# Layer 1 of tiles 4 to 7 with tokens on partitions

### What is the reference?

```python
xn = layernorm(x)
# layer 1: attention over the 16 heads g of the same token
qkv = (xn @ W_qkv + b_qkv).reshape(B, S, 16, 48)
q, k, v = qkv[..., :16], qkv[..., 16:32], qkv[..., 32:]
scores = einsum('bshd,bsgd->bshg', q, k) / 4
context = einsum('bshg,bsgd->bshd', softmax(scores), v)
x = x + (context.reshape(B, S, 256) @ W_out + b_out) + tree(xn)
# layer 2
xn = layernorm(x)
x = x + causal_attention(xn) + experts(xn)
```

### What was edited?

Tiles 0 to 3 go through layer 1 as before. For tiles 4 to 7 the projections now come out with tokens on partitions (`qkv1`), and both products among the heads are made elementwise in float32: for each tile 4 pieces of 128x(4x16x16) for the scores (`dot0`) and 4 for the context (`mix0`), each followed by a sum over the last axis on VectorE. Three of four products are VectorE's, the fourth GpSimd's. Softmax is by token, its sums are divided out in `even0`, and the context is turned by TensorE (`cturn0`). The stores and loads of these tiles' projections, values and contexts in DRAM are gone. The projection and the scores of tile 4 stand ahead of the slots; of the list that follows (`by_token`), the first 45% stands among the slots of tiles 0 to 3, the rest among the experts. The diff is cut to its core; left out are the buffers' places, the counting of semaphores in the new order (`nth`), and the biases of queries and keys as a row.

```diff
-NCH = TB // CH
+NCH = OWN // CH
...
-    chunk = i // CH + (2 if i % CH else 1)
-    odd, even = ((i % CH == p) * (chunk < NCH) for p in (1, 0))
-    tiles, sides = range(CH * chunk, CH * (chunk + 1)), (2 * chunk, 2 * chunk + 1)
+    sides = (2, 3) if i == 0 else ()
...
+def project(j):
+    return [(e, 0, j) for e in ("norm0", "turn0", "low0", "qkv1", "vg0", "tree0")]
+def dots(j):
+    return [("dot0", 0, Q4 * j + m) for m in range(Q4)]
+def by_token(j):
+    of = lambda *kinds: [(e, 0, j) for e in kinds]
+    more = j + 1 < TB
+    nxt, ahead = project(j + 1) if more else [], dots(j + 1) if more else []
+    mix = [("mix0", 0, Q4 * j + m) for m in range(Q4)]
+    order = of("soft0") + nxt[:2] + mix[:1] + nxt[2:4] + mix[1:2] + of("leafT0") + mix[2:3] + of("llow0") + nxt[4:] + mix[3:]
+    order += of("even0", "cturn0", "ctx0") + ahead[:1] + of("clow0", "out0") + ahead[1:2] + of("add0", "stats1") + ahead[2:3]
+    return order + of("norm1", "turn1") + ahead[3:] + of("low1")
...
+BY_TOKEN_FIRST, BY_TOKEN_ALONE = 5, 45
...
-    for i in range(OWN + 2):
-        alone += slot(i) + ([("wload0", 0, 0)], [], [("wload", 0, 0)], [("wload", 0, 1)], [], [])[i]
-        if i >= WW:
-            n = i - WW
-            alone += [("wload", 0, n + 1)] * (n > 0) + [("WH", 0, n), ("WL", 0, n)]
-    alone.insert(alone.index(("exp0", 0, Q4)), ("weights0", 0, 3))
-    rest = [e for i in range(OWN + 2, TB + 3) for event in slot(i)
-            for e in [event] + [None] * (3 if i > TB and event[0] in ("ctx0", "clow0", "add0", "norm1", "turn1") else 0)]
-    cut = rest.index(("low1", 0, OWN - 1)) + 7
-    alone += rest[:cut] + [("logits", 0, 0)]
-    beside = rest[cut:]
+    alone += project(OWN) + dots(OWN)
+    own = []
+    for i in range(OWN + 3):
+        own += slot(i) + ([("wload0", 0, 0)], [], [("wload", 0, 1)], [("wload", 0, 0)],
+                          [("WH", 0, 0), ("WL", 0, 0)], [("wload", 0, 2), ("WH", 0, 1), ("WL", 0, 1)],
+                          [("wload", 0, 3), ("WH", 0, 2), ("WL", 0, 2)])[i]
+    own.insert(own.index(("exp0", 0, Q4)), ("weights0", 0, 3))
+    tokens = [e for j in range(OWN, TB) for e in by_token(j)]
+    cut = len(tokens) * BY_TOKEN_ALONE // 100
+    first_slot = len(slot(0)) + 1
+    alone += spread(own[:first_slot], tokens[:BY_TOKEN_FIRST]) + spread(own[first_slot:], tokens[BY_TOKEN_FIRST:cut])
+    for j in range(TB):
+        if ("tree0", 0, j) in alone:
+            alone.remove(("tree0", 0, j))
+            alone.insert(alone.index(("vg0", 0, j)) + 1, ("tree0", 0, j))
+    alone.append(("logits", 0, 0))
     experts, end = expert_order(), 5
     lead = find_max(1)[:LEAD]
-    beside = spread(beside + keys_order() + find_max(0), experts[:-end]) + spread(lead, experts[-end:])
+    beside = spread(tokens[cut:] + keys_order() + find_max(0), experts[:-end]) + spread(lead, experts[-end:])
...
+        def products(eng, n, mix):
+            j, m = divmod(n, Q4)
+            i, heads = other(j), slice(Q4 * m, Q4 * m + Q4)
+            shape = [P, Q4, H, DK]
+            if mix:
+                a, b = S1[i][:, heads, :].unsqueeze(2).to_broadcast(shape), V1[i].unsqueeze(1).to_broadcast(shape)
+            else:
+                a, b = QK1[i][:, 0, heads, :].unsqueeze(2).to_broadcast(shape), QK1[i][:, 1, :, :].unsqueeze(1).to_broadcast(shape)
+            return eng.tensor_tensor(prod(j)[2 if m == POOL_PIECE else m % 2], a, b, ALU.mult)
...
+                elif kind in ("dot0", "mix0") and n % Q4 == 0:
+                    i = other(n // Q4)
+                    mix = kind == "mix0"
+                    if mix:
+                        pool.wait_ge(s["probs_ready"], i + 1)
+                        pool.wait_ge(s["v0_ready"], nth("vg0", n // Q4) + 1)
+                    else:
+                        pool.wait_ge(s["qk1_evac"], i + 1)
+                    if i == 0 and not mix:
+                        pool.wait_ge(s["bias_ready"], 16)
+                    elif i == 2 and not mix:
+                        pool.wait_ge(s["e0_scored"], Q4 * CH)
+                    else:
+                        pool.wait_ge(s["summed"], PIECES * i + Q4 * mix)
+                    products(G, n + POOL_PIECE, mix).then_inc(s["pprod_ready"], 1)
...
+                elif kind in ("dot0", "mix0"):
+                    j, m = divmod(n, Q4)
+                    i, mix = other(j), kind == "mix0"
+                    at, made = PIECES * i + Q4 * mix, 2 * POOL_PIECE * i + POOL_PIECE * mix
+                    def multiply(piece):
+                        products(V, Q4 * j + piece, mix).then_inc(s["prod_ready"], 1)
+                    def add_up(piece):
+                        if piece == POOL_PIECE:
+                            dve.wait_ge(s["pprod_ready"], 2 * i + mix + 1)
+                        else:
+                            dve.wait_ge(s["prod_ready"], made + piece + 1)
+                        heads = slice(Q4 * piece, Q4 * piece + Q4)
+                        to = QK1[i][:, 0, heads, :] if mix else S1[i][:, heads, :]
+                        V.tensor_reduce(to, prod(j)[2 if piece == POOL_PIECE else piece % 2], AX.X, ALU.add).then_inc(s["summed"], 1)
+                    if m == 0:
+                        if mix:
+                            dve.wait_ge(s["probs_ready"], i + 1)
+                            dve.wait_ge(s["v0_ready"], nth("vg0", j) + 1)
+                            V.tensor_reduce(sum_s[:, i % 2, :], S1[i], AX.X, ALU.add).then_inc(s["sums_ready"], 1)
+                        else:
+                            dve.wait_ge(s["qk1_evac"], i + 1)
+                            if i == 0:
+                                dve.wait_ge(s["bias_ready"], 16)
+                            elif i == 2:
+                                dve.wait_ge(s["e0_scored"], Q4 * CH)
+                        multiply(0)
+                        multiply(1)
+                    elif m == 1:
+                        if mix:
+                            dve.wait_ge(s["sums_ready"], i + 1)
+                            step.did(V.reciprocal(sum_s[:, i % 2, :], sum_s[:, i % 2, :]))
+                        add_up(0)
+                        dve.wait_ge(s["summed"], at + 1)
+                        multiply(2)
+                    elif m == 2:
+                        add_up(1)
+                        add_up(2)
+                    else:
+                        add_up(3)
+                elif kind == "soft0":
+                    i = other(n)
+                    dve.wait_ge(s["summed"], PIECES * i + Q4)
+                    step.did(V.tensor_reduce(top_s[:, :], S1[i], AX.X, ALU.max))
+                    V.tensor_tensor(S1[i], S1[i], top_s[:, :].unsqueeze(2).to_broadcast([P, H, H]), ALU.subtract).then_inc(s["shift_ready"], 1)
+                elif kind == "even0":
+                    i = other(n)
+                    dve.wait_ge(s["summed"], PIECES * (i + 1))
+                    by_head = lambda a: a.rearrange("p (c b) d -> p c b d", c=KD)
+                    to = QK1[i][:, 1, :, :].rearrange("p h d -> p (h d)").rearrange("p (d b c) -> p c b d", b=H // KD, c=KD)
+                    V.tensor_tensor(to, by_head(QK1[i][:, 0, :, :]),
+                                    by_head(sum_s[:, i % 2, :].unsqueeze(2).to_broadcast([P, H, DK])), ALU.mult).then_inc(s["ctx_ready"], 1)
...
+                elif kind == "qkv1":
+                    i = other(n)
+                    act.wait_ge(s["qkv1_done"], i + 1)
+                    if i == 2:
+                        act.wait_ge(s["e0_scored"], Q4 * CH)
+                    A.copy(QK1[i].rearrange("p s (c b) d -> p (s c) b d", c=KD),
+                           PS[:, BANK[event], :].rearrange("p (a d b) -> p a b d", d=DK, b=H // KD)).then_inc(s["qk1_evac"], 1)
+                elif kind == "soft0":
+                    i = other(n)
+                    act.wait_ge(s["shift_ready"], i + 1)
+                    A.activation(S1[i], S1[i], ACT.Exp, scale=SCALE).then_inc(s["probs_ready"], 1)
...
+                elif kind == "ctx0" and n >= OWN:
+                    act.wait_ge(s["ctxT0_done"], other(n) + 1)
+                    if n == OWN:
+                        act.wait_ge(s["partsq_stored"], 16 * NCH)
+                        act.wait_ge(s["partsk_stored"], 16 * NCH)
+                    else:
+                        act.wait_ge(s["out_done"], nth("out0", n - 1) + 1)
+                    A.copy(clo[:, 0, 0:KD, :], in_blocks(PS[:, BANK["cturn0", 0, n], 0:D])).then_inc(s["cxhigh_ready"], 1)
...
+                elif kind == "qkv1":
+                    pe.wait_ge(s["xlow_ready"], n + 1)
+                    if n == OWN:
+                        pe.wait_ge(s["bias_ready"], 16)
+                    bias(PS[:, BANK[event], :], BQK, 2 * D)
+                    three(PS[:, BANK[event], :], lambda a, k: xb[:, 1, a, k, tokens(n)],
+                          lambda z, k: w0_r[:, z, k, 0:2 * D], False).then_inc(s["qkv1_done"], 1)
+                elif kind == "cturn0":
```

(145 more changed lines are left out.)

63 lines of the change are left out of this document (32 added, 31 removed), and 1 row of the table LAST_READ.

### Where does the old version spend its time?

How to read it: one execution, slowest core, us unless ns; L and a number is a source line. 1 busy time by engine, 2 the same in 40 slices (tenths; PEclk the granted TensorE clock), 3 DMA queues, 4 the chain that set the end, 5 groups by cost and what they waited for, 6 DMA issues and landing times.

```text
span 372.6 us, 6132 instructions; the slowest of 8 cores (365.3 to 372.6 us)
## 1 busy us (share of the span) xinstructions
PE 295.3 (79%) x2228; PEld 223.0 (60%) x2228; DVE 222.2 (60%) x466; ACT 170.8 (46%) x322; POOL 116.8 (31%) x207
## 2 busy tenths in 40 slices
PE   1354690978297639999999999998988889898984
PEld 0353690968296629878887888955654344444353
DVE  4173380677269636475388598489675858676023
ACT  3051162475057415164554466324135647565760
POOL 4043144005433571447166663335350000000000
PEclk9995696698889857899999999999999989999996
DMA  8548898759886999305253436980006700000001
GB/s 154 103 90 179 141 111 192 174 100 117 200 159 143 153 203 213 69 6 141 73 124 114 113 106 193 184 270 30 0 0 125 149 2 4 0 2 0 2 2 56
DMA packets 81408, 39.09 MB, mean 105 GB/s; under 512 B 58037, under 2 KB 76090, under 8 KB 80994
## 3 DMA queue, kind: packets, MB, share of 16 engines
q1 hardware_dynamic: 78850, 34.99, 46.2%
q10 hardware_dynamic: 2304, 3.67, 4.1%
q0 software_dynamic: 224, 0.03, 0.1%
HBM read 29.32 MB, written 9.22 MB: 103 GB/s over the span
## 4 chain that ended last, share of the span: by engine, by line
PE 51%; DVE 14%; DMA 13%; issue 8%; SPq 6%; ACT 6%; POOL 1%; ACTq 1%; POOLq 0%
PE PS L1114 25%; DMA scr_qk<-piece 6%; PE PS L1313 5%; PE PS L1276 4%; PE PS L1300 4%; DVE nmp L903 3%; PE PS L1172 3%; DMA piece<-scr_qk 3%; DVE piece L733 2%; DMA piece<-scr_c 2%; SPq L524 2%; DMA piece<-in_b_o 2%; SPq L543 2%; PE PS L1191 2%; ACT piece L959 1%
## 5 line engine op out<-in xcount | busy, mean ns | idle before, releaser
L1114 PE MATMUL PS<-xb,piece 128*128 128x512 f32 (+1 forms) x336 | 81.0, 389 | 7.8 <-DVE xb L733 7.5
L903 DVE TENSOR_REDUCE nmp<-PS 128x1 f32<-128x512 f32 (+1 forms) x96 | 53.5, 596 | 27.6 <-PE PS L1279 25.1
L1114 PEld LDWEIGHTS PS<-xb,piece 128*128 128x128 f32 x336 | 59.3, 207 | 17.9 <-DVE xb L733 7.9
L1094 ACT ACTIVATE piece<-PS 128x1024 f32<-128x1024 f32 (+3 forms) x64 | 42.5, 706 | 19.6 <-PE PS L1303 11.1
L1114 PE MATMUL PS<-piece,piece 128*128 128x512 f32 (+1 forms) x216 | 44.9, 351 | 0.0
L1172 PE MATMUL PS<-piece,piece 104*128 104x128 bf16 x128 | 16.8, 296 | 31.6 <-DMA piece<-scr_qk 22.0
L832 DVE TENSOR_REDUCE nm<-PS 128x4 f32<-128x512 f32 x32 | 20.0, 684 | 34.6 <-PE PS L1172 34.6
L720 POOL TENSOR_TENSOR piece<-piece,piece 128x512 fp32r<-128x512 f32 x20 | 30.1, 1505 | 32.9 <-ACT piece L1060 32.9
L1114 PEld LDWEIGHTS PS<-piece,piece 128*128 128x128 f32 x216 | 34.3, 191 | 4.8
L1172 PEld LDWEIGHTS PS<-piece,piece 104*128 104x128 bf16 x128 | 14.0, 121 | 33.2 <-issue 24.8
L1276 PE MATMUL PS<-piece,piece 103*128 103x512 bf16 (+1 forms) x96 | 31.7, 356 | 1.7 <-DVE nmp L903 1.5
(11 more groups left out here) (150 smaller groups left out, 527.2 us busy)
## 6 DMA issues: line engine op xcount, KB each, us to landing
scr_qk<-piece SPq DMA_DIRECT2D x8, 384.0 KB, 7.0
piece<-scr_qk SPq DMA_DIRECT2D x16, 192.0 KB, 3.9
piece<-in_w_gate SPq DMA_DIRECT2D x10, 256.0 KB, 3.9
piece<-in_w_up SPq DMA_DIRECT2D x10, 256.0 KB, 4.3
piece<-in_w_down SPq DMA_DIRECT2D x10, 256.0 KB, 4.8
piece<-scr_qk SPq DMA_DIRECT2D x16, 128.0 KB, 4.1
piece<-scr_v SPq DMA_DIRECT2D x8, 256.0 KB, 3.9
piece<-scr_cmb ACTq DMA_DIRECT2D x8, 256.0 KB, 3.5
```

Source lines behind the costliest of these rows:

```text
L903: V.tensor_reduce(nmp[:, hh, i, part:part + 1], PS[:, BANK[event], 0:a_width(i, part)], AX.X, ALU.max).then_inc(s["a_maxed"], 1)
L1094: A.activation(PT[n % 2][:, 2 * p:2 * p + 2, 0:w], PS[:, 2 * p:2 * p + 2, 0:w], ACT.Exp, scale=SCALE).then_inc(s["p_ready"], 1)
L1114: last = M.matmul(to, left(a, k), right(z, k), start=start and n == 0, stop=stop and n + 1 == len(passes))
```

### How long did it take before?

| what | value |
|---|---|
| time, median of 3 runs | 373.65 us (372.87 to 374.4) |
| the profiled execution, its own time | 374.37 us |
| its span on the slowest core | 372.6 us |
| PE busy | 295.3 us (79%) |
| DVE busy | 222.2 us (60%) |
| ACT busy | 170.8 us (46%) |
| POOL busy | 116.8 us (31%) |
| chain of waits, largest shares | PE 51%; DVE 14%; DMA 13%; issue 8% |
| DMA | 39.09 MB, 58037 of 81408 packets under 512 B |

### Faster or slower?

Change in run time: +10.1%.

The changed kernel took 411.4 us (median of 4 runs, 410.05 to 413.03) where the kernel before took 373.5 us: a ratio of 1.101, with an interval of 1.097 to 1.106. The profiled execution took 411.85 us with a span of 409.9 us. The forecast was 357 us, faster.

A forecast was written before the change was run, and what follows sets the result against it. DRAM round trips were taken to pace the first stage and TensorE to bound the experts' stage, with VectorE nearly as full; 373.7 - 30 (first stage) + 13 (engines waiting for each other) = 357 us, range 343 to 373.

The forecast's parts named there:

- the DMA path: Layer 1 of tiles 0 to 3: stores of chunks 2 and 3, 7.9 + 9.1 = 17 us, leave the chain.
- 30 us off the first stage: Up to the router at 161 us: stores, loads and head products leave, less tile 4 and part of 5; 30 us gained.
- fits into the idle time of the first stage: Layer 1 of tiles 0 to 3: takes 45% of VectorE's net 46 us of new work in idle time.
- 13 us more in the experts' stage: Router to layer 2's attention: VectorE about 122 us beside TensorE's nearly 125; 13 us added for waiting on each other.
- the prediction had 34: VectorE in the experts' stage: 42 us from the other 2.2 tiles, less some 8 us that go.
- the price of a product: VectorE's products among the heads of tiles 4 to 7: a piece of 1024 elements costs 1.23 us.
- GpSimd's quarter: Products of tiles 4 to 7: VectorE was charged only 6 products and 8 sums a tile, 17 us.
- The other side: Both stages: VectorE's pieces delay short operations; first stage gives only 10 us, experts' grows 18, for 382 us; slower 0.18.

### Why was the prediction wrong?

The change costs 38 us because of the elementwise products and sums among the heads of tiles 4 to 7, most of them on VectorE. With all of them cut from 1024 elements to 64, and every instruction, wait and place in the order kept, the kernel took 374.7 us, the time of the kernel before (ratio 1.0015, interval 0.998 to 1.005), in place of 411.4 us.

**What it said of the DMA path was right.** It expected the stores of two chunks to leave the chain, and they did (DMA 13% of the chain before, 3% after). What this was worth, the rest of the change took back.

**The step that failed first: 30 us off the first stage.** It held that 45% of VectorE's new work "fits into the idle time of the first stage". The router's logits, which end the first stage, came at 148.4 us, where they had come at 147.8. The busy share said there was room (between 40 and 148 us VectorE worked 62 us before and 81 us after, of 108), but the idle time of an in-order engine is not free for the taking: short steps for which TensorE waits stand behind the pieces or hang on them. Between 40 and 148 us TensorE waited in the kernel before for the old path's loads (us in total, times, longest):

```profile
PE PS L1172 <- DMA piece<-scr_qk: 22.0, 4, 7.9
```

In the changed kernel these waits are gone, and in their place stand waits for steps of VectorE:

```profile
PE PS L1455 <- DVE piece L865: 10.9, 2, 6.2
PE PS L1341 <- DVE piece L865: 9.8, 2, 8.9
PE PS L1365 <- DVE piece L1006: 8.4, 2, 5.4
PE PS L1322 <- DVE xb L846: 7.9, 2, 4.8
```

Only some 6 of these 37 us, half of the first row, are for a step of an own tile. By the order of the kernel's list the other 31 are for steps of tiles 4 to 6: the first normalization of tiles 5 and 6 (second row) and its low parts (fourth), the context of tiles 4 and 5 (third), and the second normalization of tile 4. They stand in TensorE's fixed order ahead of matmuls of the own tiles, which wait with them. With every product and sum cut to 64 elements TensorE still waited 22.4 us for such steps of VectorE up to the logits, 10.4 of them for the context, but the logits came at 132.3 us. So the first stage could give 15.5 us, half of the 30, and the products and sums took 16.

**The second: 13 us more in the experts' stage.** From the logits to layer 2's attention, the stage grew by 35 us, from 138.9 to 174.3. Two parts of that were missing from the sum. The products and sums account for 17 us of it (157.2 us with them cut to 64 elements). The other 18 us come without them: in the kernel before TensorE was busy 133.8 of 138.9 us at a clock of 0.99. With the products and sums cut TensorE idled 17.5 us in place of 5.1, 9.7 of them for the normalization and the context of tiles 5 to 7 from VectorE, and ran at 0.91. This is read from the trace; no run isolates it, and how much of the lower clock follows from the idle time stays open. The prediction had added up two nearly full engines and put 13 us on it for waiting. It took a stage bound by TensorE (20.0 of 20 us) for one that stays so when its matmuls are replaced by steps that TensorE must wait for. VectorE's busy time there grew by 35.0 us where the prediction had 34, but by luck: some 11 of the 35 are products that took longer than 1.23 us.

**The third: the price of a product.** The prediction took 1.23 us from one tensor_tensor of that size that had run with no GpSimd work beside it. That is the median here too, but the mean is 1.72 us and the longest took 4.47 us, beside instructions of GpSimd. VectorE's busy time rose by 56 us in place of 46. With the products written as copies with one input each took 1.21 us, with GpSimd's products still beside them, and 10 cores at a granted clock of 0.856 to 0.874 took 393.9 us, where 15 cores of the changed kernel at such a clock took 401.5 and all 32 took 406.5. The time of the slowest core did not show this (ratio to the kernel before 1.095, interval 1.082 to 1.108, against 1.101). So the waits are likely some 8 to 12 of the 38 us, which is not shown as firmly as the cause of the whole, and the length of the products and sums and what it holds up is the rest.

**GpSimd's quarter.** The prediction counted it as work that VectorE is spared, 8 products of 1.23 us. With these products on VectorE as well, the mean of all 32 was 1.45 us in place of 1.72, and 15 cores at a granted clock of 0.856 to 0.875 took 400.5 us where 15 of the changed kernel took 401.5. The split gained nothing that can be seen.

**The other side.** The prediction did name this mechanism as the strongest way to a slower kernel: VectorE's new products and sums delay the short operations on which both stages hang, for 382 us. It gave slower a chance of 0.18 and the mechanism too small a size: 10 us left of the first stage's gain where 0 was left, and 18 us more for the experts where it was 35. Placing more of the new work ahead does not help: with 65% of the list in the first stage in place of 45%, the logits came 19.6 us later, the experts' stage was 13.2 us shorter, and the cores at a granted clock of 0.83 or more took 407.1 us in place of 406.5. A smaller share was not tried.

### What carries over to other kernels?

Idle time of an in-order engine counts as room only if nothing short and urgent stands behind the new work in its queue, and if no other engine's fixed order waits for the new work; look at who waits for the engine, not at its busy share. An engine that is always busy because other work fills its gaps need not get faster when that work is taken away and replaced by hand-offs: cut the new work to almost nothing first, and see whether the rest of the change gains at all. Before a product with two SBUF inputs is split between VectorE and GpSimd, look in the trace at whether such instructions of the two stretch where they overlap.

### What did the runs show of the hardware?

- A VectorE tensor_scalar of 256 elements took 3.50 us in place of 0.41, behind a GpSimd tensor_tensor of 3.42 us; a GpSimd step of 8 elements took 1.80 us in place of 0.20 beside a VectorE tensor_tensor of 1.76 us. VectorE's tensor_reduce of 1024 elements took 1.21 us in all 32 cases, and a copy written as a tensor_reduce over an axis of length one did too.
- Cut to 64 elements, most products among the heads took 0.27 us, but two of them took 6.2 us in a row at 132 us, while two GpSimd instructions of together 6.9 us ran. Here the wait followed the length of the other engine's instruction, not of one's own.
- The 24 small matmuls of the logits took 2.93 us in the kernel before and 5.25 us in the changed one, where TensorE had been busy 7.3 of the 20 us ahead of them (12.8 before) and the granted clock was at its lower level of 1.2 GHz (0.50 between 140 and 160 us; 0.94 during these matmuls in the kernel before).
